# Four-layer kernel on eight cores: vertical taps of the spectral branch from the column transform's table, side taps with shared products on VectorE and GpSimd

**Trace summary.** The page is one execution under the profiler, slowest core; times in us unless marked ns, Lnnn a source line. Parts: engine busy times, 40 slices in busy tenths (PEclk is TensorE's granted clock), DMA queues, the critical chain, the costliest instruction groups (busy, mean ns, idle before and its releaser), DMA issues.

```text
span 2466.3 us, 23889 instructions; the slowest of 8 cores (2456.5 to 2466.3 us)
## 1 busy us (share of the span) xinstructions
PE 1808.6 (73%) x6962; PEld 815.8 (33%) x6962; DVE 2250.6 (91%) x2252; ACT 1389.1 (56%) x2323; POOL 2115.7 (86%) x684
## 2 busy tenths in 40 slices
PE   1667667767767766776776676676569899799888
PEld 0212222222222222222222222222125455598777
DVE  3399999999999999999999999999969999799878
ACT  0466666666666667666676766666533222365322
POOL 1499999999999999999999999999949899666356
PEclk9788888888888888888888888888779999899899
DMA  5566777666777766677776666777610000000001
GB/s 160 94 98 114 113 104 119 109 94 100 119 109 106 118 107 95 104 121 105 110 120 97 97 111 116 104 114 117 102 48 0 0 1 0 1 14 13 10 25 45
DMA packets 123251, 205.75 MB, mean 83 GB/s; under 512 B 23792, under 2 KB 28912, under 8 KB 121968
## 3 DMA queue, kind: packets, MB, share of 16 engines
q1 hardware_dynamic: 120288, 202.72, 50.0%
q10 hardware_dynamic: 2832, 1.49, 0.3%
HBM read 13.29 MB, written 4.19 MB: 7 GB/s over the span
## 4 chain that ended last, share of the span: by engine, by line
POOL 37%; issue 16%; DVE 15%; PE 15%; DMA 7%; ACT 5%; SPq 3%; ACTq 1%; POOLq 0%; DVEq 0%
POOL arena L1003 18%; PE bank L424 15%; POOL arena L1013 7%; DMA arena<-arena 6%; POOL over L1022 5%; SPq L365 3%; DVE v_part L1303 3%; POOL arena L994 3%; DVE arena L1174 3%; POOL over L1025 3%; DVE arena L1166 2%; ACT bank L728 2%; POOL over L1028 1%; DVE arena L1313 1%; ACT L733 1%
## 5 line engine op out<-in xcount | busy, mean ns | idle before, releaser
L1166 DVE TENSOR_TENSOR_SCAN arena<-bank,state,arena 128x512 f32<-128x512 f32 x1024 | 1225.8, 1263 | 58.2 <-issue 46.4
L1003 POOL TENSOR_TENSOR arena<-arena 128x2048 f32<-128x2048 f32 x256 | 1154.3, 4542 | 10.2 <-DMA arena<-arena 10.2
L728 ACT ACTIVATE bank<-arena,a_neg 128x512 f32<-128x512 f32 x1024 | 700.4, 688 | 545.0 <-DVE arena L1166 539.8
L424 PE MATMUL bank<-arena,w_early 128*128 128x512 f32 x960 | 526.4, 671 | 77.5 <-ACT arena L781 34.0
L424 PE MATMUL bank<-arena,w_c 128*128 128x512 f32 x704 | 406.6, 714 | 153.9 <-DVE arena L1182 152.0
L424 PE MATMUL bank<-arena,sum_sel 128*32 128x512 f32 x2048 | 317.3, 708 | 252.9 <-DVE arena L1174 249.7
L1013 POOL TENSOR_TENSOR arena<-arena 128x2048 f32<-128x2048 f32 x96 | 434.0, 4521 | 66.0 <-ACT state L717 66.0
L1174 DVE TENSOR_TENSOR arena<-arena,bank 128x2048 f32<-128x2048 f32 x160 | 362.8, 2267 | 16.0 <-PE bank L424 15.9
L424 PEld LDWEIGHTS bank<-arena,w_early 128*128 128x128 f32 x960 | 188.8, 212 | 422.4 <-issue 361.7
L424 PEld LDWEIGHTS bank<-arena,w_c 128*128 128x128 f32 x704 | 159.2, 232 | 360.1 <-DVE arena L1182 184.2
L424 PE MATMUL bank<-v_part,w_hl 128*128 128x256 f32 x1728 | 227.7, 292 | 22.0 <-DVE v_part L1303 19.4
(11 more groups left out here) (136 smaller groups left out, 1911.8 us busy)
## 6 DMA issues: line engine op xcount, KB each, us to landing
arena<-arena SPq DMA_DIRECT2D x512, 256.0 KB, 4.7
arena<-arena SPq DMA_DIRECT2D x768, 64.0 KB, 4.0
xres<-in_x SPq DMA_DIRECT2D x8, 1024.0 KB, 12.7
out<-arena SPq DMA_DIRECT2D x16, 256.0 KB, 2.0
arena<-over SPq DMA_DIRECT2D x32, 64.0 KB
arena<-in_w SPq DMA_DIRECT2D x2, 576.0 KB, 5.8
arena<-in_t_rot SPq DMA_DIRECT2D x1, 1024.0 KB, 6.9
arena<-in_conv_rows ACTq DMA_DIRECT2D x1, 512.0 KB
```

Source lines behind the costliest of these rows:

```text
L424: return pe.matmul(dst, lhs, rhs, start=start, stop=stop)
L728: act.activation(da_ps[i % DA_BANKS][:, :], delta_rep[h][:, d, :], ACT.Exp, scale=a_neg[:, QUADS * k + d:QUADS * k + d + 1]).then_inc(S["d ...
L1003: pool.tensor_tensor(chain[q % X_BUFS], du_rep[h], b_sb[g].unsqueeze(1).broadcast_to([C, QUADS, T]), ALU.mult).then_inc(S["drive_ready"], 1)
L1166: dve.tensor_tensor_scan(x, da_ps[i % DA_BANKS][:, :], x, state[:, QUADS * k + d:QUADS * k + d + 1], ALU.mult, ALU.add).then_inc(S["scan_r ...
```

**Old kernel.**

| what | before |
|---|---|
| time, median of 3 runs | 2466.22 us |
| profiled execution, its own time | 2468.09 us |
| its span (slowest core) | 2466.3 us |
| spans of the eight cores | 2456.5 to 2466.3 us |
| busy share: PE / DVE / ACT / POOL | 73% / 91% / 56% / 86% |
| chain that ended last: POOL / DVE / PE / issue | 37% / 15% / 15% / 16% |

**Task.**

```python
def _L3_conv_ref(x, weight, conv_bias, bias):
    TRUNC = 16
    conv_out = conv(x, weight, padding='SAME') + conv_bias[None, :, None, None]
    x_fft = jnp.fft.fftn(x, axes=(2, 3))[..., :TRUNC, :TRUNC]
    w_pad = jnp.pad(weight, ((0, 0), (0, 0), (0, H - kh), (0, W - kw)))
    k_fft = jnp.fft.fftn(w_pad, axes=(2, 3))[..., :TRUNC, :TRUNC]
    out_fft = jnp.einsum('bcxy,kcxy->bkxy', x_fft, k_fft)
    out = jnp.fft.ifftn(out_fft, s=(H, W), axes=(2, 3)).real
    return out + conv_out + bias[0]
```

**Patch.** The table `fh` now holds the column transform for three vertical shifts, so that each matmul makes 96 columns instead of 32: taps 1, 4 and 7 (the middle column) come from TensorE in four banks. ScalarE brings them to SBUF, scaled, and adds the constant to the one element that needs it. The two side taps of a row are the cosine product of the middle tap plus and minus one cross product. VectorE makes them for the rows 0 and 1, GpSimd for row 2. `o_ps` is one bank instead of a quarter of each of four, with one eviction. The order of TensorE's queue is changed, and three of the four parts of the second weights' split go ahead of their former place, into the waits of the group norm; the second `high_products` of ScalarE and the second `low_products` of VectorE come later.

```diff
+    fw[:, :, 0], fw[:, :, 1] = np.cos(two_pi * np.outer(w + 1, fr)), -np.sin(two_pi * np.outer(w + 1, fr))
+    fh = np.zeros((H, 2, 3, 2, MODES))
+    for ky in range(3):
+        c, s = (f(two_pi * np.outer(hh + ky, fr)) for f in (np.cos, np.sin))
+        fh[:, 0, ky] = np.stack([c, -s], 1)
+        fh[:, 1, ky] = np.stack([s, c], 1)
...
 TensorE
-            pe.wait_ge(S["grstd_ready"], 4)
+            pe.wait_ge(S["dftw_ready"], TILES)
+            pe.wait_ge(S["conv2_done"], 2 * TILES)
             pe.wait_ge(S["dftt_ready"], 16 * TILES)
-            for fy in range(MODES):
-                mm(work0[:, 32 * fy:32 * (fy + 1)], dft_wt[:, 2 * fy, :], fh[:, 0:32], stop=False)
-                m = mm(work0[:, 32 * fy:32 * (fy + 1)], dft_wt[:, 2 * fy + 1, :], fh[:, 32:64], start=False)
-            m.then_inc(S["spec_ps"], 1)
+            for b in range(4):
+                for f in range(4):
+                    dst, fy = spec_ps[b][:, 96 * f:96 * (f + 1)], 4 * b + f
+                    mm(dst, dft_wt[:, 2 * fy, :], fh[:, 0:96], stop=False)
+                    m = mm(dst, dft_wt[:, 2 * fy + 1, :], fh[:, 96:192], start=False)
+                m.then_inc(S["spec_ps"], 1)
...
+            def tap(k, first=False, last=False):
+                for j in range(4):
+                    m = mm(o_ps[:, C * j:C * (j + 1)], x_tap[:, k, C * j:C * (j + 1)], w3[:, k, :],
+                           start=first and j == 0, stop=last and j == 3)
+                return m
+            pe.wait_ge(S["base_ready"], 5)
+            tap(1, first=True)
+            tap(4)
+            tap(7)
             pe.wait_ge(S["w_split"], 2)
             conv(0, 0, 3, False)
-            for k in range(TAPS):
-                pe.wait_ge(S["xt_ready"], k + 1)
-                if k == CONV_AT:
-                    conv(1, 1, 3, False)
-                ...
-            m.then_inc(S["o_ps"], 1)
+            pe.wait_ge(S["xt_ready"], 2)
+            tap(2)
+            tap(0)
+            pe.wait_ge(S["xt_ready"], 4)
+            tap(5)
+            tap(3)
+            pe.wait_ge(S["xtp_ready"], 2)
+            tap(8)
+            tap(6, last=True).then_inc(S["o_ps"], 1)
+            conv(1, 1, 3, False)
 ScalarE
-            for p in range(2):
-                high_products(p, p, 3)
+            high_products(0, 0, 3)
+            act.wait_ge(S["grstd_ready"], 4)
+            for b in range(4):
+                act.wait_ge(S["spec_ps"], b + 1)
+                act.activation(middle[:, b], spec_ps[b][:, 0:384].rearrange("p (f y c) -> p y f c", f=4, y=3),
+                               ACT.Copy, scale=grstd).then_inc(S["base_ready"], 1)
+            act.wait_ge(S["dc_ready"], 1)
+            act.wait_ge(S["base_ready"], 4)
+            act.activation(middle[:, 0, :, 0, 0:1], ..., ACT.Identity, scale=grstd, bias=dc_shift).then_inc(S["base_ready"], 1)
+            high_products(1, 1, 3)
             act.wait_ge(S["o_ps"], 1)
-            for j in range(4):
-                a = act.activation(o_t[:, j, :], o_ps[j][:, 0:C], ACT.Copy)
-            a.then_inc(S["o_ready"], 1)
+            act.activation(o_t.rearrange("p j k -> p (j k)"), o_ps[:, :], ACT.Copy).then_inc(S["o_ready"], 1)
 GpSimd, after transform(1, 1, 3)
+            pool.wait_ge(S["base_ready"], 5)
+            for r in range(2):
+                pool.tensor_tensor(x4[:, :, r, :], b4[:, :, 1 - r, :], s4[:, :, r, :], ALU.mult).then_inc(S["rotp_done"], 1)
+            pool.tensor_tensor(x_tap[:, 6, :], x_tap[:, 7, :], rot_cos, ALU.mult).then_inc(S["rotp_done"], 1)
+            pool.wait_ge(S["rotp_done"], 3)
+            pool.tensor_tensor(x_tap[:, 8, :], x_tap[:, 6, :], cross_pool, ALU.add).then_inc(S["xtp_ready"], 1)
+            pool.wait_ge(S["xtp_ready"], 1)
+            pool.tensor_tensor(x_tap[:, 6, :], x_tap[:, 6, :], cross_pool, ALU.subtract).then_inc(S["xtp_ready"], 1)
 VectorE, group_norm(3)
+                if layer == 3:
+                    dve.wait_ge(S["w_rounded"], 2)
+                    split_part(1, 0)
                 dve.wait_ge(S["mv_ready"], s)
                 dve.wait_ge(S["gmean_ps"], s)
...
+                if layer == 3:
+                    split_part(1, 1)
+                    split_part(1, 2)
                 dve.wait_ge(S["grstd_ready"], s)
 VectorE, after the first windows
-            split_weights(1)
+            split_part(1, 3).then_inc(S["w_split"], 1)
             low_products(0, 0, 3)
...
-            for k in range(1, TAPS):
-                axis, of = (1, k - 1) if k % 3 else (0, k - 3)
-                dve.wait_ge(S["xt_ready"], k)
-                rotate(x_tap[:, k, :], x_tap[:, of, :], axis, k)
-                if k == CONV_AT - 1:
-                    low_products(1, 1, 3)
+            def side_taps(y):
+                base = x_tap[:, 3 * y + 1, :]
+                ...
+                for r in range(2):
+                    dve.tensor_tensor(x4[:, :, r, :], b4[:, :, 1 - r, :], s4[:, :, r, :], ALU.mult)
+                dve.tensor_tensor(x_tap[:, 3 * y, :], base, rot_cos, ALU.mult).then_inc(S["rot1_done"], 1)
+                dve.wait_ge(S["rot1_done"], y + 1)
+                dve.tensor_tensor(x_tap[:, 3 * y + 2, :], x_tap[:, 3 * y, :], cross, ALU.add).then_inc(S["xt_ready"], 1)
+                dve.wait_ge(S["xt_ready"], 2 * y + 1)
+                dve.tensor_tensor(x_tap[:, 3 * y, :], x_tap[:, 3 * y, :], cross, ALU.subtract).then_inc(S["xt_ready"], 1)
+            dve.wait_ge(S["base_ready"], 5)
+            side_taps(0)
+            side_taps(1)
+            low_products(1, 1, 3)
```

More of the change, by code:

```diff
@@ L50 @@
 BC_BANKS = 4
-WINS1, W2_AT, W3_AT, CONV_AT = 3, 6, 6, 5
+WINS1, W2_AT, W3_AT = 3, 6, 6
 TURN_LAG, DFT_LAG, TURNED_LAG, KEEP_LAG = 1, 2, 3, 4
@@ L111, in shape_tables @@
 def shape_tables():
-    f = np.float64
-    eye = np.eye(C, dtype=f)
+    eye = np.eye(C, dtype=np.float64)
     mean = np.full((C, C), 1.0 / C)
@@ L130, in shape_tables @@
     fw = np.zeros((W, MODES, 2))
-    fw[:, :, 0], fw[:, :, 1] = np.cos(two_pi * np.outer(w, fr)), -np.sin(two_pi * np.outer(w, fr))
+    fw[:, :, 0], fw[:, :, 1] = np.cos(two_pi * np.outer(w + 1, fr)), -np.sin(two_pi * np.outer(w + 1, fr))
     cos_h, sin_h = np.cos(two_pi * np.outer(hh, fr)), np.sin(two_pi * np.outer(hh, fr))
[L133 to L138, removed]
+    fh = np.zeros((H, 2, 3, 2, MODES))
[3 more added lines that the diff above has]
+        fh[:, 1, ky] = np.stack([s, c], 1)
+    rot = np.zeros((2, MODES, 2, MODES))
+    for r in range(2):
+        rot[0, :, r, :] = np.cos(two_pi * fr)[:, None]
+        rot[1, :, r, :] = (1, -1)[r] * np.sin(two_pi * fr)[:, None]
     ta = np.zeros((4, 2, MODES, TILES, ROWS, 4, 2))
@@ L155, in shape_tables @@
         "t_shift_sel": shift_sel,
-        "t_fw": fw.reshape(W, 32), "t_fh": fh.reshape(H, 64), "t_rot": rot.reshape(1, -1),
+        "t_fw": fw.reshape(W, 32), "t_fh": fh.reshape(H, 6 * 2 * MODES), "t_rot": rot.reshape(1, -1),
         "t_ta": ta.reshape(C, TILES * 32), "t_tb": np.stack([tb[:, :, 0], -tb[:, :, 1]], 1).reshape(C, T),
@@ L231, in build @@
         state_sel_raw = arena0[:, 12 * C:12 * C + DS]
-        arena = sb("arena", [C, 24324 + ROWS * PAIRS - RING * TAPS * T])
+        arena = sb("arena", [C, 24324 + ROWS * PAIRS - 2 * T + 8 * MODES - RING * TAPS * T])
         take = carve(arena)
@@ L245, in build @@
         tab_b = take(T)
-        fw, fh, rot = take(2 * MODES), take(4 * MODES), take(4 * T)
+        fw, fh, rot = take(2 * MODES), take(12 * MODES), take(2 * T)
+        rot_cos, rot_sin = rot[:, 0:T], rot[:, T:2 * T]
         win = [take(6 * PADW).rearrange("p (r w) -> p r w", r=6) for _ in range(2)]
@@ L261, in build @@
         dft_wt = dft_flat.rearrange("p (f c) -> p f c", f=2 * MODES)
-        rot_tmp = gated[0]
+        cross, cross_pool = gated
         lower_half = take(1)
@@ L284, in build @@
             x_tap = prods[1]
+            middle = x_tap.rearrange("p (y x) (b f c) -> p x b y f c", x=3, b=4, f=4)[:, 1]
         v_parts += [sb(f"v_part{2 + k}", [C, SIZE], F32R)[:, :] for k in range(2)]
@@ L292, in build @@
         da_ps, c_ps, mid_ps, y_ps = bank[0:DA_BANKS], bank[3], bank[4:6], bank[6:8]
-        o_ps = bank[1:4] + bank[6:7]
+        o_ps, spec_ps = bank[1], bank[6:8] + bank[4:6]
         low_ps = bank[2:4]
@@ L312, in build @@
             rowt_ps dc_ready rowt_ready dftw_ps dftw_ready dftt_ready spec_ps
-            xt_ready rot1_done o_ps o_ready ta_ready low_ps low_ready
+            base_ready xt_ready xtp_ready rot1_done rotp_done o_ps o_ready ta_ready low_ps low_ready
             own_rows win3 v_ready3 v_high3 v_low3 conv3_ready mid_ready3 mixed3 conv3_done out_ready pads_done""".split()
@@ L652, in _ @@
             group_norm(3)
-            pe.wait_ge(S["grstd_ready"], 4)
+            pe.wait_ge(S["dftw_ready"], TILES)
+            pe.wait_ge(S["conv2_done"], 2 * TILES)
             pe.wait_ge(S["dftt_ready"], 16 * TILES)
-            for fy in range(MODES):
```

(57 more changed lines are left out.)

**Forecast.** The prediction took the last stretch, between third and fourth layer, to become bound by TensorE. From 2466 us it subtracted 4 and, for the clock, 4.5: about 2457.5 us, range 2450 to 2464; without the clock, 2462.

**Effect.** New time over old: 0.9973, so close to no change.

The changed kernel took 2459.93 us, the median of eight runs, against 2467.25 us for the kernel before, of which more runs were made beside it. The ratio of the times is 0.9973, with a 95% interval of 0.9963 to 0.9984: 4 to 9 us faster, about 7 us by the medians. Two of the executions before (2528.82 and 2536.78 us) and one after (2545.06 us) fell in a state in which the cores of one die run at a lower clock, and the ratio leaves them out.

What follows compares the result with a forecast made beforehand.

Steps and rivals of the forecast that it cites:

- a shorter stretch of taps: Between third and fourth layer: less TensorE work after the middle taps, hidden handover and earlier low products, 4 us, certain in kind.
- the handover: From last taps to first low rows: TensorE's 1.35 us of idling now hides under the second convolution.
- earlier low products: After the second convolution: the first low products start earlier, worth 1 us.
- That the records would not get longer: Column transform: 96 moving columns keep records at 216 ns, set by the 128-column weight load at clock 0.50.
- the clock's term: Column transform: three times the streaming raises TensorE's clock after some 3 us, gaining 4 to 5 us; given 60%.
- How much of VectorE's work the change took off the chain: After the transform: all eight rotations on VectorE, about 2.13 us each, 17 us in all, were on the chain.
- So the stretch becomes bound by TensorE: Taps: VectorE and GpSimd need about 11 us even serialised, instead of 17, while TensorE has three taps and a convolution.
- The prediction's own measure of the disturbance: Side taps: a GpSimd sum of 384 elements took 2.34 us beside VectorE, 0.83 us without.
- The term for TensorE's own work: From the middle taps: 72 tap and 72 convolution records, about 20 us at 142 ns average, against 22 us before.
- The strongest other side: Side taps stretch beyond 17 us by port contention and the weights' split in the norm's chain delays windows: 2469 us.

**Why the prediction was right, and which of its terms were not.**

The prediction was 2457.5 us, a little faster, in two terms: about 4 us from a shorter stretch of taps, and 4.5 us because a transform with 96 moving columns instead of 32 would bring TensorE's clock up. The kernel took 2459.93 us, 7.3 us less than before, inside the range of 2450 to 2464. The stages between the last group norm and the end, as medians over the eight cores in us, beside the gain that was forecast:

| stage | before | changed | gain | forecast |
|---|---|---|---|---|
| start of the norm to the transform | 6.5 | 6.8 | -0.3 | 0 |
| column transform | 13.8 | 9.9 | 4.0 | 4.5 |
| its end to the end of the last tap and the second convolution | 21.3 | 19.0 | 2.3 | 2 |
| from there to the third convolution | 9.6 | 8.2 | 1.4 | 1.35 for the handover, 1 for earlier low products |
| from there to the end | 90.1 | 90.4 | -0.2 | 0 |
| sum | 141.4 | 134.2 | 7.2 | 8.5 |

The columns of medians add up to within 0.1 us; of the forecast, the 4.35 us outside the transform were taken as 4.

**The main cause is the granted clock of TensorE, and what keeps it up.** The change gained 7.2 us between the last group norm and the end. With the transform narrowed to 32 columns again and all else of the change left in, 4.2 of the 7.2 us were gone: the transform's 64 matmuls, as the trace records them, took 13.84 us at a granted clock of 0.50, against 9.9 us when they were wide. The lower of the clock's two levels is 1.2 GHz; 1.00 is 2.4 GHz.

**That the records would not get longer** was right. In the first 3.6 us, at half clock, 17 records of 96 columns passed, exactly as many as of 32.

**The size of the clock's term**, 4 to 5 us in the transform, was a little high. It gave 3.9 us there, as the clock rose only after about 5 us and not after 3: the window from 3.6 to 7.6 us after the transform's start has a granted clock of 0.77. No row of the kernel before stood behind the 3 us. With the narrow transform the third convolution started 4.9 us later: 4.0 from the transform, 1.8 from the first three taps, which had a slow start too, less 0.9 because TensorE no longer waited for VectorE. It gave back 0.7 by its own shorter run (6.4 us instead of 7.1): 4.2 us at the end. The Trainium skill, in "TensorE: Matmul & The Clock Gate", Part 1, says that "the default state is throttled, and activity releases the throttle". The trace agrees with that, and with its two states. It does not bear out that page's table where it ties full clock to a busy TensorE: before the change the engine was busy 13.83 of 13.83 us, with records of 32 columns, and stayed at 0.50; here the measurement decides.

**That the clock's term stands by itself**, to be added to the other, was wrong, though the sum did not show it. With the wide transform put alone into the kernel before, the transform took 10.0 us, 3.8 less, but the stretch gained only 0.5 us. VectorE's eight rotations could not feed the taps: TensorE was busy 5.0 of 9.3 us, its clock fell, and the second convolution took 7.13 us instead of 4.58. Filling those waits with useless matmuls brought it back to 4.58 us and gained 3.0 us. So the rest of the change is worth 3.0 us alone and 6.7 us (7.2 less 0.5) with the wide transform: it is also what lets the clock's gain reach the end. Of the 3.0 us, 1.4 are the hidden handover and 1.4 the shorter way from the transform to the last record; no run took the removed rotations apart from the new order of TensorE's queue.

**How much of VectorE's work the change took off the chain** was misread. The prediction put all eight rotations, 17 us, on the chain of the kernel before. The chain on the slowest core held five of them and one low product, 12.1 us, from 2342.24 to 2354.38; the other three ran beside the second convolution:

```profile
2350.70 1.67 DVE v_part L1303
...
2353.67 0.70 DVE over L1384
```

**The step that missed is "So the stretch becomes bound by TensorE", by 0.7 us.** The prediction had VectorE and GpSimd disturb each other, and put them at 11 us at most, which held, but thought it harmless behind TensorE's work. TensorE was through with three taps, a convolution and the first two side taps after 9.0 us, while VectorE's two groups of side taps took 9.7 us, from 2337.49 to 2347.18; TensorE waits 0.66 us for the last of them. Beside GpSimd an operation of 128x512 took VectorE up to 1.67 us; without it 0.69. With the third group given to VectorE too, three groups took 8.5 us, TensorE no longer waited, and the stretch was 2.0 us shorter: 0.9 by the earlier third convolution, 1.1 by that convolution's higher clock (0.72 instead of 0.58), whose cause is open. The split between the engines, part of this change, therefore costs 2.0 us in the stretch; the whole times cannot tell the two kernels apart (ratios to the kernel before of 0.9979 and 0.9973). "SBUF — State Buffer" of the Trainium skill says under "Who interferes with whom" that a VectorE instruction with two SBUF inputs contends with a GpSimd instruction that reads SBUF; this case's traces agree, 1.67 against 0.69 us. The prediction's own measure of the disturbance, a GpSimd sum of 2.34 us beside VectorE and 0.83 us without it, was half misread: for 0.7 of the 0.83 us VectorE was at work too, on an operation with one of its inputs in PSUM.

**The term for TensorE's own work** came out, 2.3 us where 2 were forecast, but with luck: both of its sides were too large. The 144 records after the middle taps were put at 20 us, by an average of 142 ns from a stretch in which one convolution ran at a lowered clock (6.08 us at 0.72). They took 17.9 us with their waits, as each convolution was at full clock (4.56 us). The 22 us before were those of the slowest core, the only one of the eight on which the second convolution was slow; from the end of the transform to the last of these records it needed 22.8 us, the seven others 21.3.

**The handover**, 1.35 us, was right: from the last of those records to the third convolution 9.6 us became 8.2. With the second convolution put back ahead of the last two taps the third started 1.1 us later, and 0.6 us of that reached the end. **The earlier low products**, 1 us, brought nothing: those of the first tile started 0.9 us earlier (11.5 us after the start of the norm instead of 12.4, on core 1), but TensorE waited for them in neither kernel. The small losses of the table, 0.3 us ahead of the transform and 0.2 us behind the third convolution's start, had no term in the prediction; the second is the third convolution's own run, 7.1 instead of 6.9 us, the first is open.

**The strongest other side**, the split of the weights in the norm's chain, did not occur: the first window was started 5.5 us after the start of the norm in both kernels. The three parts placed there took 0.49 to 0.55 us each, where they had taken about 1.5 us each beside GpSimd.

**What to carry to other kernels.**

An average over records taken at a lowered clock is no price for the same work at full clock; read the granted clock with each duration, and ask what the engine did just before. A gain on one engine counts only as far as its supplier keeps up, and on TensorE starved time can be paid twice, in waiting and in the slower work after it. Moving a third of a job to GpSimd was no help here, where both engines read their operands from SBUF: measure the pair, not the two alone.

**What the runs showed of the hardware that was not expected.**

- A TensorE with no gap at all did not win its full clock by that: 64 weight loads with 32 moving columns each stayed at 0.50 for 13.8 us on all eight cores; with 96 columns each the clock rose within the transform, on all eight cores.
- Useless matmuls made a kernel faster. With 22 of them in the waits between the taps, the stretch from the last group norm to the end went from 140.9 to 137.9 us.
- VectorE lost more to GpSimd than GpSimd took over. Two groups of side taps took 9.7 us beside GpSimd's one group, three groups alone 8.5 us.
